# Graph propagations with two float16 parts in five banks instead of three bfloat16 parts in nine

### Which function is being tuned?

```python
h = jnp.maximum(_layernorm(x, axis=-1), 0.0)
x = x + _L0_gnn_ref(src, dst, h)             # two propagations
...
h = jnp.maximum(_layernorm(x, axis=-1), 0.0)
x = x + _L2_gnn_ref(h, edge_index, L2_gnn_lap_coefs, L2_gnn_mf_weights)   # ten propagations

def prop(h):                                 # in the third layer
    return jax.ops.segment_sum(enorm[:, None] * h[src], dst, num_segments=N)
for n in range(2, K + 1):                    # K = 10
    outs.append(bn * outs[-1] + cn * outs[-2] + an * prop(outs[-1]))
```

### Which lines change?

The features are split into two float16 parts instead of three bfloat16 parts; the low part is multiplied by 4096 before it is rounded and divided by 4096 when the sums are read from PSUM. The moving operand has 96 columns. Five destinations share a bank, so a propagation has five banks of work; its first one writes five PSUM banks at once and the other four take three banks in turn. VectorE reads a bank with two operations instead of one reduction. In the ten propagations of the third layer it makes the two parts in three operations, before it adds to `x`; it does eight counted operations on a bank of five tiles, where it did nine on three. The scratch tile `TR` moves, and a wait is added behind the loop.

```diff
 PART = 3 * D
-TPB = 3
+XPART = 2 * D
+LOW = 4096.0
+TPB = 5
...
-        XP = [scr[:, k * 1800:(k + 1) * 1800].bitcast(BF16).rearrange("p (q j f) -> p q j f", j=3, f=D) for k in range(2)]
+        XP = [scr[:, k * 1800:k * 1800 + NT * D].bitcast(F16).rearrange("p (q j f) -> p q j f", j=2, f=D) for k in range(2)]
...
-                    if b > 5:
-                        pe.wait_ge(s_bank, before + (b - 4))
-                    elif 0 < b < 4 and not (isinstance(before, int) and before == 0):
-                        pe.wait_ge(s_bank, before + (b - 3))
+                    if b == 4:
+                        pe.wait_ge(s_bank, before + 2)
+                    elif b == 1 and not (isinstance(before, int) and before == 0):
+                        pe.wait_ge(s_bank, before)
                     if b == 0:
 
                         for c, (q0, q1) in enumerate(BANKS):
                             pe.wait_ge(s_xp, before + (c + 1))
                             for q in range(q0, q1):
                                 for m in range(TPB):
-                                    last = nc.tensor.matmul(psum[:, m, 0:PART], lhsT=adj_blk[:, q, m, :], rhs=parts[:, q, :, :],
+                                    last = nc.tensor.matmul(psum[:, m, 0:XPART], lhsT=adj_blk[:, q, m, :], rhs=parts[:, q, :, :],
                                                             start=(q == 0), stop=(q == NT - 1))
                     else:
                         for m in range(m0, m1):
                             for q in range(NT):
-                                last = nc.tensor.matmul(psum[:, 3 + (b - 1) % 5, (m - m0) * PART:(m - m0 + 1) * PART], lhsT=adj_blk[:, q, m, :],
+                                last = nc.tensor.matmul(psum[:, TPB + (b - 1) % 3, (m - m0) * XPART:(m - m0 + 1) * XPART], lhsT=adj_blk[:, q, m, :],
                                                         rhs=parts[:, q, :, :], start=(q == 0), stop=(q == NT - 1))
...
             def bank_of(b):
 
                 if b == 0:
-                    return psum[:, 0:TPB, 0:PART].rearrange("p m (c f) -> p m f c", c=3)
-                return psum[:, 3 + (b - 1) % 5, 0:(BANKS[b][1] - BANKS[b][0]) * PART].rearrange("p (m c f) -> p m f c", c=3, f=D)
+                    return psum[:, 0:TPB, 0:D], psum[:, 0:TPB, D:XPART]
+                both = psum[:, TPB + (b - 1) % 3, 0:(BANKS[b][1] - BANKS[b][0]) * XPART].rearrange("p (m c f) -> p m c f", c=2, f=D)
+                return both[:, :, 0, :], both[:, :, 1, :]
+
+            def sum_of(y, b, c):
+                high, low = bank_of(b)
+                c.do(vec.tensor_scalar(y, low, 1.0 / LOW, None, ALU.mult))
+                return vec.tensor_tensor(y, y, high, ALU.add)
 
             def split(parts, z, r, m0, m1):
 
                 X = parts[:, m0:m1, :, :]
                 V.do(vec.tensor_copy(X[:, :, 0, :], z))
                 V.do(vec.tensor_tensor(r, z, X[:, :, 0, :], ALU.subtract))
-                V.do(vec.tensor_copy(X[:, :, 1, :], r))
-                V.do(vec.tensor_tensor(X[:, :, 2, :], r, X[:, :, 1, :], ALU.subtract))
+                V.do(vec.tensor_scalar(X[:, :, 1, :], r, LOW, None, ALU.mult))
...
             for b in range(0, NB, 3):
-                m0, m1 = BANKS[b][0], BANKS[b + 2][1]
+                m0, m1 = BANKS[b][0], BANKS[min(NB, b + 3) - 1][1]
                 V.do(vec.tensor_tensor(Z2[:, 0:m1 - m0, :], PA[:, m0:m1, :], bc(dinv_in[:, m0:m1]), ALU.mult))
                 split(XP[0], Z2[:, 0:m1 - m0, :], R2S[:, 0:m1 - m0, :], m0, m1)
-                dve.sem_inc(s_xp, 3)
+                dve.sem_inc(s_xp, min(NB, b + 3) - b)
+            V.did(vec.tensor_scalar(st(8), dinv_in[:, :], LOW, None, ALU.mult))
...
-                        vec.tensor_reduce(y, bank_of(b), AX.X, ALU.add).then_inc(s_bank, 1)
+                        sum_of(y, b, L).then_inc(s_bank, 1)
                         dve.wait_ge(s_bank, i * (2 * NB) + ((2 + u) * NB + b + 1))
                         L.do(vec.tensor_tensor(y, y, bc(st(0)[:, m0:m1]), ALU.mult))
                         L.do(vec.scalar_tensor_tensor(pn, pn, rec[:, bass.ds(n + K, 1)], y, ALU.mult, ALU.add))
+                        X = XP[1 - u][:, m0:m1, :, :]
+                        L.did(vec.tensor_tensor(X[:, :, 0, :], pn, bc(dinv_in[:, m0:m1]), ALU.mult))
+                        L.do(vec.tensor_tensor(r, pn, bc(st(8)[:, m0:m1]), ALU.mult))
+                        L.do(vec.scalar_tensor_tensor(X[:, :, 1, :], X[:, :, 0, :], -LOW, r, ALU.mult, ALU.add))
+                        dve.sem_inc(s_xp, 1)
                         L.did(vec.scalar_tensor_tensor(x3[:, m0:m1, :], pn, small[:, bass.ds(n + 49, 1)], x3[:, m0:m1, :], ALU.mult, ALU.add))
-                        L.do(vec.tensor_tensor(y, pn, bc(dinv_in[:, m0:m1]), ALU.mult))
-                        X = XP[1 - u][:, m0:m1, :, :]
-                        L.do(vec.tensor_copy(X[:, :, 0, :], y))
-                        L.do(vec.tensor_tensor(r, y, X[:, :, 0, :], ALU.subtract))
-                        L.do(vec.tensor_copy(X[:, :, 1, :], r))
-                        L.do(vec.tensor_tensor(X[:, :, 2, :], r, X[:, :, 1, :], ALU.subtract))
-                        dve.sem_inc(s_xp, 1)
                 assert L.n == PER
+            dve.wait_ge(v_l2, K // 2 * PER)
```

More of the change, by code:

```diff
@@ L427, in gnn @@
         TY = scr[:, 6000:6000 + TPB * D].rearrange("p (q f) -> p q f", f=D)
-        TR = scr[:, 6144:6144 + TPB * D].rearrange("p (q f) -> p q f", f=D)
+        TR = scr[:, 6240:6240 + TPB * D].rearrange("p (q f) -> p q f", f=D)
         Z2, R2S = (scr[:, 1800 + k * 3 * TPB * D:1800 + (k + 1) * 3 * TPB * D].rearrange("p (q f) -> p q f", f=D) for k in range(2))
@@ L1580, in _ @@
                     dve.wait_ge(s_prop, n * NB + b + 1)
-                    vec.tensor_reduce(y, bank_of(b), AX.X, ALU.add).then_inc(s_bank, 1)
+                    sum_of(y, b, V).then_inc(s_bank, 1)
                     dve.wait_ge(s_bank, n * NB + b + 1)
@@ L1840, in _ @@
             L = Count(dve, v_l2)
-            PER = 2 * (1 + 8 * NB)
+            PER = 2 * (1 + 7 * NB)
             with dve.Fori(0, K // 2) as i:
```

### What does the profiler show before the change?

How to read it: one execution, slowest core, us unless ns; L and a number is a source line. 1 busy time by engine, 2 the same in 40 slices (tenths; PEclk the granted TensorE clock), 3 DMA queues, 4 the chain that set the end, 5 groups by cost and what they waited for, 6 DMA issues and landing times.

```text
span 2753.9 us, 69116 instructions
## 1 busy us (share of the span) xinstructions
PE 2269.0 (82%) x18953; PEld 1563.8 (57%) x18954; DVE 1883.9 (68%) x6605; ACT 1014.4 (37%) x2847; POOL 1539.3 (56%) x1633
## 2 busy tenths in 40 slices
PE   2998899867788677674999998888888888888886
PEld 1444489655666455443999998544444444444443
DVE  7999975458877777777766667655555555555555
ACT  2557760125555444442000000444444444444443
POOL 5027777746666777772000000577777777777774
PEclk9999989868877667776999999799999999999998
DMA  1000000123333333332000000333333333333332
GB/s 40 2 10 1 1 3 3 44 74 80 79 80 82 81 85 85 88 84 49 2 3 3 3 3 7 51 53 53 51 53 53 53 52 52 53 52 53 51 53 35
DMA packets 258665, 121.35 MB, mean 44 GB/s; under 512 B 155416, under 2 KB 257352, under 8 KB 258480
## 3 DMA queue, kind: packets, MB, share of 16 engines
q1 hardware_dynamic: 208064, 86.41, 13.3%
q0 software_dynamic: 50416, 32.47, 9.4%
HBM read 110.68 MB, written 8.05 MB: 43 GB/s over the span
## 4 chain that ended last, share of the span: by engine, by line
POOL 20%; PE 16%; issue 14%; DVE 2%; POOLq 0%; ACT 0%; DMA 0%; DVEq 0%; ACTq 0%
POOL adj L677 20%; PE psum L830 12%; PE psum L825 2%; PE psum L1000 1%; PE psum L1022 0%; PE psum L1032 0%; PE psum L1038 0%; PE psum L1025 0%; POOLq L670 0%; PE psum L1016 0%; DMA adj<-node_table,adj 0%; PE psum L848 0%; DVE scr L1852 0%; ACT scr L1229 0%; DVE adj L1905 0%
## 5 line engine op out<-in xcount | busy, mean ns | idle before, releaser
L677 POOL DMA_INDIRECT adj<-node_table,adj x784 | 742.7, 947 | 716.3 <-issue 701.6
L651 POOL DMA_INDIRECT scr<-msg_table,scr x504 | 478.9, 950 | 219.0 <-issue 150.9
L830 PE MATMUL psum<-scr,adj 128*128 128x144 bf16 x6600 | 414.5, 226 | 0.0
L830 PEld LDWEIGHTS psum<-scr,adj 128*128 128x128 f16 x6600 | 412.9, 98 | 0.0
L923 PE MATMUL psum<-scr 125*128 125x192 f32 x672 | 225.7, 456 | 161.5 <-DVE scr L1678 94.3
L1924 DVE CAST adj<-psum 128x192 bf16<-128x192 f32 x196 | 70.1, 358 | 294.8 <-PE psum L1038 294.8
L633 POOL DMA_INDIRECT rec_table<-rel_b,idx_msg x168 | 166.2, 989 | 181.7 <-DVE idx_msg L1450 128.1
L923 PEld LDWEIGHTS psum<-scr 125*128 125x128 f32 x672 | 139.3, 249 | 212.2 <-issue 205.4
L1285 ACT ACTIVATE adj<-psum,adj 128x512 f32<-128x512 f32 x196 | 134.7, 687 | 252.7 <-PE psum L1032 204.2
L1130 ACT ACTIVATE adj<-psum 128x250 f32 (+1 forms) x392 | 181.2, 486 | 118.0 <-PE psum L775 113.6
L1022 PE MATMUL psum<-adj 64*128 64x512 f32 x392 | 221.3, 645 | 0.8 <-ACT adj L1272 0.8
(11 more groups left out here) (362 smaller groups left out, 3906.4 us busy)
## 6 DMA issues: line engine op xcount, KB each, us to landing
scr<-msg_table SPq DMA_DIRECT2D x336, 93.8 KB
adj<-rel_rows SPq DMA_DIRECT2D x196, 128.0 KB
adj<-node_table,adj POOLq DMA_INDIRECT x784
scr<-src_rows SPq DMA_DIRECT2D x84, 128.0 KB
scr<-msg_table,scr POOLq DMA_INDIRECT x504
adj<-in_edge_attr_dram SPq DMA_DIRECT2D x390, 16.0 KB
msg_table<-scr SPq DMA_DIRECT2D x25, 192.0 KB, 2.0
rec_table<-rel_b,idx_msg POOLq DMA_INDIRECT x168
```

Of the source, the lines that this page charges most:

```text
L651: pool.indirect_dma_start(out=GM[:, k % 3, t * D:(t + 1) * D], out_offset=None, in_=msg_table, in_offset=bass.IndirectOffsetOnAxis(ap=IDX[ ...
L677: pool.indirect_dma_start(out=G3[:, k, t, 0:D], out_offset=None, in_=node_table, in_offset=bass.IndirectOffsetOnAxis(ap=IDX3[:, k, t:t + 1 ...
L830: last = nc.tensor.matmul(psum[:, 3 + (b - 1) % 5, (m - m0) * PART:(m - m0 + 1) * PART], lhsT=adj_blk[:, q, m, :], rhs=parts[:, q, :, :], ...
```

### How long did it take before?

| | |
|---|---|
| median of 3 runs | 2762.18 us (2761.55 to 2763.73) |
| the profiled execution | 2756.14 us, span 2753.9 us |
| busy PE, PEld, DVE, ACT, POOL | 2269.0, 1563.8, 1883.9, 1014.4, 1539.3 us |
| mean granted TensorE clock | 0.906 |
| first layer's propagations | about 418 to 498 us of the span |
| third layer's propagations | about 1300 to 1709 us of the span |

### What was expected?

The prediction took TensorE to bound the kernel in the twelve propagations. From 2762 us it subtracted 125 (third layer) and 10 (first layer), other terms cancelling, giving 2627 us, range 2606 to 2655.

### Faster or slower?

New time over old: 0.9545, so faster.

The changed kernel takes 2637.92 us (median of 4 runs, 2632.79 to 2638.53) against 2762.23 us: the ratio is 0.9545, 95% interval 0.9529 to 0.9562, or 124.3 us less. The profiled execution has a span of 2630.7 us.

The account below looks back on a forecast made before the run.

Parts of the forecast that it names:

- The feared case: Propagation matmuls: load not hidden behind fewer columns, 70 ns a pair instead of 62.8, adding 54 us, 2816 us; slower 0.02.

### Why was the prediction right?

The main cause of the 124.3 us (2762.23 to 2637.92) is the matmul's rate in the ten propagations of the third layer. They run back to back on TensorE, and a matmul went from 62.8 to 42.8 ns when its moving operand went from 144 to 96 columns. The chain of waits shows 125.4 us for ten propagations (39.10 to 26.56 us each). With TensorE's loop over them written out in both kernels, so that nothing else stands between the matmuls, the change takes 127.2 us off (2746.24 to 2619.01); the executions of the changed one lie between 2612.45 and 2623.18 us, so the two agree. It is the number of columns and not their type: in the kernel before, with 96 bfloat16 columns and nothing else changed, a matmul took 43.2 ns where TensorE did not wait.

- *The load of a weight block, which every matmul needs, is hidden behind the columns, so two thirds of the columns give 42 to 43 ns.* Right: 500 matmuls of a propagation took 21.25 us, 42.5 ns each. The feared case, load and columns one after the other at 70 ns, did not come. The Trainium skill ("TensorE: Matmul & The Clock Gate", Back-to-back issue gap) gives N / 2.4 + 2.5 ns as the gap of an isolated matmul with N columns at the higher clock, by which one would estimate 42.5 ns at 96 columns and 62.5 at 144. The trace agrees with both, in a stream. The Trainium skill's sustained figure in the same section, about 81 ns at 128 columns, does not fit here; the measured 62.8 ns at 144 columns decides.
- *The ten propagations are on the path and give 125 us.* Right in the matmuls, 125.4 us. The step left out that both kernels stand still whenever TensorE's loop over them, five passes of two propagations, jumps back to its head: TensorE idles for 2.3 to 3.2 us at each of the four jumps, and at all but one of them it then runs at a lower granted clock (0.74 to 0.77 on the mean until the first bank is done). These four returns cost 15.4 us before and 20.2 us after, so 4.8 us of the gain were given back.
- *VectorE does not become the bound, because its eight operations on five tiles are about 3.7 us against 5.3 us of matmuls.* Right: an operation on 240 elements took 401 to 469 ns, VectorE waits 100 us in all for TensorE's banks in the third layer, and inside the loop's body TensorE never waits for the last bank's parts, as forecast. It was close, though, and it needed the change on VectorE: with only the third part dropped from the matmuls of the kernel before, nine banks and the old operations kept, VectorE became the bound, with 3.56 us for a bank of three tiles against 3.2 us of matmuls, and the kernel took 2686.72 us. The lighter work is what counts, not the five banks: with two parts and the new operations in nine banks again, VectorE took 2.95 us for such a bank and the kernel 2635.89 us, the same as the change. Which of VectorE's edits counts most was not tried.
- *The first layer's two propagations shorten by 25 us but only 10 us reach the path, because GpSimd's scatter of records sets the start of the second layer.* The mechanism was right and the term mis-sized: 1.8 us reached it, by the start of the second layer's first gather (581.22 to 579.40 us). The step took the slack between the records and the transposes that need them, 565.7 to 577.6 us, as time that could be won. But that time is VectorE's and TensorE's own work behind the records, in program order. What could be won was only how late VectorE came to the records. In the kernel before it came to them from its copies without a wait, at 559.78 us; in the changed kernel it stood 22.93 us and took them up as they landed, at 557.93 us, 1.85 us earlier. Leaving out one of the two propagations altogether, with the loop written out, changed the time by 1.4 us (2617.60 against 2619.01) and only made that wait longer (44.15 us).
- *Larger splits ahead of the first propagation and a longer chain behind the last one cancel to within a microsecond.* Right in size: from the layer norm to the end of the first propagation 12.56 us went (51.35 to 38.79 us), as much as its matmuls give, and the chain behind the last matmul got 0.9 us shorter (4.56 to 3.67 us), not longer.

The sum: 125.4 us of matmuls less 4.8 us at the loop's returns, and 1.8 us from the first layer, is 122.4 us of the 124.3 measured; the rest is less than the executions of the changed kernel differ among themselves (2632.79 to 2638.53 us). The sum of the prediction was 135 us, 8 us too high in the first layer and 5 us in the loop; the forecast of 2627 us was 11 us too low. Both errors went the same way, and the range was wide enough for them.

### What carries over to other kernels?

Where TensorE streamed pairs of weight load and matmul without a gap, the time followed the moving columns: 62.8 ns at 144, 42.5 ns at 96, while a pair with one column took 30 ns. The rate is to be read as busy time over count, not from the mean of one instruction. Cutting columns shortens only a stretch whose other engine has room (here 76 us without VectorE's lighter work, 124 with it): set VectorE's chain for a bank beside the matmuls of a bank first. Where a shortened stage meets a second strand, the gain is the time by which the data of the second strand had been waiting (here 1.85 us), and not the time between its marks further down (here 12 us).

### What did the runs show of the hardware?

A return of TensorE's loop over two propagations (1250 pairs of weight load and matmul) costs 2.8 to 8.3 us, and it changes with things that do nothing to the loop's own work. Four returns cost 15.4 us in the kernel before, 20.2 in the changed one and 16.9 in the changed one with nine banks. They cost 32 us when 625 matmuls were left out ahead of the loop and the loop stayed as it was. The time falls into three pieces: a stop of 2.3 to 3.2 us, at 9 of the 16 returns a second stop after 26 to 41 matmuls (0.16 to 2.11 us), and matmuls at a lower granted clock. Windows of the changed kernel around the first return (start:end, length, busy us and count of PE, PEld, DVE, ACT, POOL, granted clock, DMA share, GB/s):

```profile
1307.00:1355.00 48.00, 48.00 (x1132) 47.93 (x1128) 29.80 (x73) 0.00 (x0) 0.00 (x0) 1.00 0.01 3
1355.00:1358.00 3.00, 0.08 (x2) 0.00 (x0) 2.71 (x7) 0.00 (x0) 0.00 (x0) 1.00 0.02 5
1358.00:1361.00 3.00, 2.78 (x42) 2.58 (x43) 0.83 (x3) 0.00 (x0) 0.00 (x0) 0.64 0.02 5
1361.00:1365.30 4.30, 4.30 (x88) 4.30 (x89) 0.00 (x0) 0.00 (x0) 0.00 (x0) 0.85 0.02 4
```

After the 3 us in which it stood, TensorE's granted clock is 0.64 and then 0.85 on the mean, a mix of its two levels (1.00 is 2.4 GHz, 0.50 is 1.2 GHz); ahead of the stop it was 1.00. Not every return has the fall: at the second return of the kernel before TensorE stood 2.35 us, the granted clock stayed at 1.00 (1466.00 to 1471.20 us), and the return cost 2.8 us, the least of all. Written out, the loop has neither stop nor fall, and the changed kernel is 18.9 us faster (2619.01 us); the kernel before gains 14.0 us against the one timed beside it (2760.28 to 2746.24 us). What moves the second stop from one kernel to the other was not tried.

The Trainium skill ("Runtime: NRT & Kernel Launch", Instruction fetch mechanics) says that a taken branch to a target outside the window of instructions on hand waits for a transfer of them. The first stop, and its absence when the loop is written out, agree with that. The traces show such transfers, on a queue whose count fell when TensorE's loop alone was written out (the pages' lines of DMA queues, with the loop and then with it written out: packets, MB, share):

```profile
q8 instruction: 116, 1.90, 0.3%
```

```profile
q8 instruction: 107, 1.75, 0.3%
```

So the loop brings in nine blocks of some 16 KB more over its four returns. One block comes between 1355 and 1356 us, in the stop of the changed kernel; written out, none comes between 1353 and 1358 us. That TensorE stands still for this block is argued from that and not shown.
